# Counting edges from the permuted tiles with one 16-bit product a tile, and two waits of TensorE moved ahead of the aggregation

### What is the reference?

```python
C = 0.5 * (cos(edge_length * PI / 10) + 1) * (edge_length <= 10) * (edge_length >= 0)
for l in range(6):
    W = ssp(edge_attr @ mlp_w1[l] + mlp_b1[l]) @ mlp_w2[l] + mlp_b2[l]    # ssp(x) = softplus(x) - log 2
    W = W * C[:, None]
    xf = h @ conv_w1[l]
    agg = segment_sum(xf[src] * W, dst, 2500)
    h = h + (ssp(agg @ conv_w2[l] + conv_b2[l]) @ lin_w[l] + lin_b[l])
```

```python
for l in range(3):
    agg = segment_sum(h[src], dst, 2500)
    z = (1 + eps[l]) * h + agg
    h = relu(z @ W1[l] + b1[l]) @ W2[l] + b2[l]
```

### Which lines change?

The counting now takes the permuted tiles. Their sources lie in one block of 125, so one product of 128 x 128 in bf16 counts a tile: `src_hot` (source within the block) times `dst_hot` (target within the window of 128), into one of the two halves of `ps_pair`. Each tile is added by itself, 128 elements, to the plane of its block, at an address that VectorE works out from `block_i` and `pbase_i` once for four tiles (`count_places`). The source within the block is kept from the records in a new table `plocal`, one more copy for each group of the preparation. The twelve tiles have one step each, 3 to 14; TensorE counts a step later, and VectorE adds in that step. TensorE waits for the addition of tile q-2.

There is no plane of totals any more, so `sum_counts` sums over the 20 blocks; `turn` and `sums` of the second network follow the blocks of 125 nodes.

TensorE's waits for the attribute tile and for `ssp_done` of a step's attribute product stand ahead of the aggregation of the step before (but for step 0). `log_done` is one semaphore instead of four. The tables grow from 704 to 792 columns.

```diff
-NCOL = N + WIN
+NCOL = -(-(N + PWIN) // F) * F
...
-COUNT_STEP = [4, 4, 5, 6, 7, 8, 9, 10, 11, 12, 13, 13]
+COUNT_STEP = list(range(3, 15))
...
-        counts = sb("counts", [P, NB + 1, NCOL], bf16)
+        counts = sb("counts", [P, BLOCKS, NCOL], bf16)
+        flat_counts = counts[:, :, :].rearrange("p b n -> p (b n)")
...
-        src_low = sb("src_low", [P, NG * TPG], i16)
-        src_pair = sb("src_pair", [P, NG * TPG], i16)
-        low_hot = sb("low_hot", [P, 2, LOW], bf16)
-        pair_hot = sb("pair_hot", [P, 2, NB * WIN], bf16)
-        upper = low_hot[:, 0, :]
-        dst_hot = sb("dst_hot", [P, 2, TPG, WIN], bf16)
+        src_hot = sb("src_hot", [P, TPG, P], bf16)
+        dst_hot = sb("dst_hot", [P, TPG, PWIN], bf16)
+        upper = sb("upper", [P, P], bf16)
         ones_mat = sb("ones_mat", [P, P], bf16)
         still = sb("still", [P, 1], bf16)
         rel_count = sb("rel_count", [P, BT])
-        low_count = sb("low_count", [P, BT])
-        pair_count = sb("pair_count", [P, BT])
-        in_window = sb("in_window", [P, 3, BT])
+        local_count = sb("local_count", [P, BT])
...
-        mm1_done, log_done, ssp_done = (slot_sems(s) for s in ("mm1_", "log_", "ssp_"))
+        mm1_done, ssp_done = (slot_sems(s) for s in ("mm1_", "ssp_"))
+        log_done = sem("log_done")
...
-        count_added = sem("count_added")
+        count_added = slot_sems("count_added", TPG)
...
                 uses.wait_count(tile_hot[t], j)
-                if t == 0:
-                    uses.wait_count(count_added, j - 1)
-                for first in range(0, NB * WIN, 512):
-                    end = min(first + 512, NB * WIN)
-                    pe.matmul(ps_c[:, first:end], low_hot[:, q % 2, :], pair_hot[:, q % 2, first:end],
-                              start=(t == 0), stop=(t == TPG - 1), skip_group_check=True)
-                pe.matmul(ps_c[t * WIN:(t + 1) * WIN, NB * WIN:(NB + 1) * WIN], ones_mat[:, 0:WIN], dst_hot[:, j % 2, t, :],
-                          start=False, stop=(t == TPG - 1), skip_group_check=True).then_inc(tile_counted[t], 1)
-
+                uses.wait_count(count_added[(q - 2) % TPG], (q - 2) // TPG)
+                pe.matmul(ps_t[q % 2][:, 0:PWIN], src_hot[:, t, :], dst_hot[:, t, :],
+                          start=True, stop=True).then_inc(tile_counted[t], 1)
...
                         for i in range(U):
-                            uses.wait_attr(i)
-                            uses.wait(ssp_done, i - 2)
+                            if i == 0:
+                                uses.wait_attr(i)
+                                uses.wait(ssp_done, i - 2)
                             pe.matmul(ps_h[i % 2][:, :], edge_w[0:G1, EW_W1:EW_W1 + F], attr[:, i % AS, :],
...
                                 count_tile(uses, q)
+                            if i + 1 < U:
+                                uses.wait_attr(i + 1)
+                                uses.wait(ssp_done, i - 1)
                             if i >= 4:
                                 aggregate(uses, i - 4)
...
-                pe.matmul(ps_turn[c % 2][:, 0:nodes_in(c)], ones_mat[:, :], counts[:, NB, c * CH:c * CH + nodes_in(c)],
-                          start=True, stop=True).then_inc(total_summed, 1)
+                for b in range(BLOCKS):
+                    mm = pe.matmul(ps_turn[c % 2][:, 0:nodes_in(c)], ones_mat[:, :], counts[:, b, c * CH:c * CH + nodes_in(c)],
+                                   start=(b == 0), stop=(b == BLOCKS - 1))
+                mm.then_inc(total_summed, 1)
...
-                for j in range(CH // P):
-                    mm = pe.matmul(ps_turn[c % 2][:, j * P:(j + 1) * P], hT[:, c * CH + j * P:c * CH + (j + 1) * P],
+                for j in range(PIECE):
+                    mm = pe.matmul(ps_turn[c % 2][:, j * P:(j + 1) * P], hT[:, (c * PIECE + j) * BLK:(c * PIECE + j) * BLK + P],
...
-                    mm = pe.matmul(ps_t[c % 2][:, 0:nodes_in(c)], parts[r][:, b * P:(b + 1) * P],
-                                   counts[:, b, c * CH:c * CH + nodes_in(c)], start=first, stop=last)
+                    mm = pe.matmul(ps_t[c % 2][:, 0:nodes_in(c)], parts[r][0:BLK, b * P:(b + 1) * P],
+                                   counts[0:BLK, b, c * CH:c * CH + nodes_in(c)], start=first, stop=last)
...
-            steps.did(dve.tensor_scalar(src_part, src_all, LOW - 1, None, ALU.bitwise_and))
-            steps.sync()
-            steps.did(dve.tensor_copy(src_low[:, :], src_part))
-            steps.sync()
-            steps.did(dve.tensor_scalar(src_part, src_all, LOW.bit_length() - 1, None, ALU.arith_shift_right))
-            steps.sync()
-            steps.did(dve.tensor_scalar(src_pair[:, :], src_part, float(WIN), 1.0, ALU.mult, ALU.add))
+            dve.memset(block_i[:, PAD + PT:PAD + NG * TPG], 0.0)
+            dve.memset(prel[:, PT:NG * TPG], -1.0)
+            dve.memset(plocal[:, PT:NG * TPG], 0.0)
+            dve.memset(pbase_kept[:, PT:NG * TPG], float(N))
+            dve.memset(src_hot[:, :, :], 0.0)
...
                 dve.tensor_copy(cut_read[:, g * TPG:(g + 1) * TPG], read_back[:, g % 3, :, COL_CUT])
+                dve.tensor_copy(plocal[:, g * TPG:(g + 1) * TPG], read_back[:, g % 3, :, COL_LOCAL])
...
-                rel_in, below, inside = (in_window[:, j, :] for j in range(3))
-                dve.tensor_copy(rel_count[:, :], rel[:, bass.ds(b * BT, BT)]).then_inc(count_slices, 1)
-                dve.tensor_copy(low_count[:, :], src_low[:, bass.ds(b * BT, BT)]).then_inc(count_slices, 1)
-                dve.tensor_copy(pair_count[:, :], src_pair[:, bass.ds(b * BT, BT)]).then_inc(count_slices, 1)
-                dve.wait_ge(count_slices, n * 8 + 3)
-                dve.tensor_scalar(rel_in, rel_count[:, :], win_now[:, 0:1], None, ALU.subtract).then_inc(count_slices, 1)
-                dve.wait_ge(count_slices, n * 8 + 4)
-                dve.tensor_scalar(below, rel_in, float(WIN), None, ALU.is_lt).then_inc(count_slices, 1)
-                dve.tensor_tensor(pair_count[:, :], pair_count[:, :], rel_in, ALU.add).then_inc(count_slices, 1)
-                dve.wait_ge(count_slices, n * 8 + 6)
-                dve.scalar_tensor_tensor(out=inside, in0=rel_in, scalar=0.0, in1=below, op0=ALU.is_ge, op1=ALU.mult
-                                         ).then_inc(count_slices, 1)
-                dve.wait_ge(count_slices, n * 8 + 7)
-                dve.tensor_tensor(pair_count[:, :], pair_count[:, :], inside, ALU.mult).then_inc(count_slices, 1)
+                dve.tensor_copy(rel_count[:, :], prel[:, bass.ds(b * BT, BT)]).then_inc(count_slices, 1)
+                dve.tensor_copy(local_count[:, :], plocal[:, bass.ds(b * BT, BT)]).then_inc(count_slices, 1)
 
             def count_hot(uses, q, n):
 
                 if q == 0:
-                    dve.wait_ge(count_slices, n * 8 + 8)
-                before = q - 2
-                uses.wait_count(tile_counted[before % TPG], before // TPG)
-                if q % TPG == 0:
-                    win, dst = windows_of(rel_count, q, TPG)
-                    dve.tensor_tensor(dst_hot[:, q // TPG % 2, :, :], win, dst, ALU.is_equal)
-                dve.tensor_scalar(low_hot[:, q % 2, :], iota[:, 0:LOW], low_count[:, q:q + 1], None, ALU.is_equal)
-                dve.tensor_scalar(pair_hot[:, q % 2, :], iota[:, 1:NB * WIN + 1], pair_count[:, q:q + 1], None,
-                                  ALU.is_equal).then_inc(tile_hot[q % TPG], 1)
-
-            def add_counts(uses, j, b):
-                start = load_start(mybir.EngineType.DVE, base_i, b * BG + (j + LEAD), START_MAX)
-                window = counts[:, :, bass.ds(start, WIN)]
-                uses.wait_count(tile_counted[TPG - 1], j)
-                uses.wait_count(count_added, j - 1)
-                dve.tensor_tensor(window, window, ps_c.rearrange("p (b w) -> p b w", w=WIN), ALU.add
-                                  ).then_inc(count_added, 1)
+                    dve.wait_ge(count_slices, n * 2 + 2)
+                uses.wait_count(tile_counted[q % TPG], q // TPG - 1)
+                dve.tensor_scalar(src_hot[:, q % TPG, 0:BLK], iota[:, 0:BLK], local_count[:, q:q + 1], None, ALU.is_equal)
+                dve.tensor_scalar(dst_hot[:, q % TPG, :], pwin_now[:, :], rel_count[:, q:q + 1], None, ALU.is_equal
+                                  ).then_inc(tile_hot[q % TPG], 1)
+
+            def count_places(j, b):
+                at = b * BT + (j * TPG + PAD)
+                columns = load_starts(mybir.EngineType.DVE, pbase_i, at, START_MAX)
+                blocks = load_starts(mybir.EngineType.DVE, block_i, at, (BLOCKS - 1) * F)
+                return [dve.snap(blocks[t] * (NCOL // F) + columns[t]) for t in range(TPG)]
+
+            def add_count(uses, q, place):
+                window = flat_counts[:, bass.ds(place, PWIN)]
+                uses.wait_count(tile_counted[q % TPG], q // TPG)
+                uses.wait_count(count_added[(q - 1) % TPG], (q - 1) // TPG)
```

(58 more changed lines are left out.)

10 lines of the change are left out of this document (5 added, 5 removed).

### What does the profiler show before the change?

The page is one execution under the profiler, slowest core; times in us unless marked ns, Lnnn a source line. Parts: engine busy times, 40 slices in busy tenths (PEclk is TensorE's granted clock), DMA queues, the critical chain, the costliest instruction groups (busy, mean ns, idle before and its releaser), DMA issues.

```text
span 6499.5 us, 130502 instructions
## 1 busy us (share of the span) xinstructions
PE 5331.1 (82%) x34529; PEld 4194.0 (65%) x34530; DVE 3774.4 (58%) x10468; ACT 2761.8 (42%) x4801; POOL 4028.7 (62%) x5030
## 2 busy tenths in 40 slices
PE   1043648999989989989999899998999889998989
PEld 0043637777767777767777677776777767777744
DVE  7321324666666666666666666666666666666632
ACT  0021314445445444445444444444454445444422
POOL 5777762666656666656666566665666656666600
PEclk5576879999999999999999999999999999999999
DMA  8265956333333333233333333333333333333300
GB/s 323 74 222 192 301 173 219 108 106 105 103 103 107 106 105 104 94 112 108 105 106 103 104 106 104 105 101 107 104 108 106 103 99 111 104 106 103 98 15 9
DMA packets 430774, 775.66 MB, mean 119 GB/s; under 512 B 55098, under 2 KB 115972, under 8 KB 427348
## 3 DMA queue, kind: packets, MB, share of 16 engines
q1 hardware_dynamic: 388108, 728.55, 35.0%
q0 software_dynamic: 20640, 34.39, 1.6%
q10 hardware_dynamic: 21928, 11.64, 0.6%
HBM read 605.57 MB, written 168.79 MB: 119 GB/s over the span
## 4 chain that ended last, share of the span: by engine, by line
PE 66%; POOL 9%; issue 9%; DVE 8%; DVEq 5%; DMA 2%; ACT 1%; SPq 1%; ACTq 0%; POOLq 0%
PE ps_a L709 16%; PE ps_h L795 13%; PE ps_a L689 13%; PE ps_w L699 12%; POOL permuted L574 9%; PE ps_pair L721 4%; DVE aggT L1460 3%; PE ps_pair L908 3%; DVE counts L1524 2%; DVEq L341 2%; PE ps_pair L723 1%; DVEq L336 1%; DVEq L430 1%; DVE hid L1599 1%; DMA hid<-permuted 0%
## 5 line engine op out<-in xcount | busy, mean ns | idle before, releaser
L592 POOL TENSOR_SCALAR phot<-pwin_now,prel_now,pcut_now 128x128 f32<-128x128 f32 x4224 | 3315.9, 800 | 1632.9 <-PE ps_a L709 1601.0
L1460 DVE TENSOR_TENSOR aggT<-aggT,ps_a 128x128 f32 x4224 | 1219.0, 289 | 1155.3 <-PE ps_a L709 598.2
L689 PEld LDWEIGHTS ps_a<-hi_mid,buffers 128*128 128x128 f32 x8448 | 1157.6, 199 | 573.0 <-issue 569.8
L1077 ACT ACTIVATE xc<-ps_h 128x512 f32<-128x512 f32 x1056 | 630.3, 597 | 2108.8 <-PE ps_h L795 2093.6
L709 PE MATMUL ps_a<-phot,ex_msg 128*128 128x128 f32 x8448 | 1267.4, 296 | 184.0 <-DVE aggT L1460 183.8
L709 PEld LDWEIGHTS ps_a<-phot,ex_msg 128*128 128x128 f32 x8448 | 1082.8, 201 | 229.8 <-issue 120.5
L795 PE MATMUL ps_h<-buffers,edge_w 112*128 112x512 f32 x2112 | 1181.2, 643 | 11.1 <-DVE hid L1599 9.7
L689 PE MATMUL ps_a<-hi_mid,buffers 128*128 x8448 | 1162.4, 282 | 3.5 <-DMA hi_mid<-node_table 3.5
L699 PE MATMUL ps_w<-edge_w,hid 128*128 128x128 f32 x8448 | 1121.1, 276 | 1.3 <-ACT ps_w L1041 1.1
L1599 DVE SCALAR_TENSOR_TENSOR hid<-xc,ps_h 128x512 f32<-128x512 f32 x1056 | 724.2, 686 | 539.8 <-PE ps_w L699 508.4
L699 PEld LDWEIGHTS ps_w<-edge_w,hid 128*128 128x128 f32 x8448 | 1035.1, 193 | 2.1 <-issue 2.1
(11 more groups left out here) (243 smaller groups left out, 3175.4 us busy)
## 6 DMA issues: line engine op xcount, KB each, us to landing
buffers<-src_select SPq DMA_DIRECT2D x1056, 256.0 KB, 2.7
buffers<-attr_permuted SPq DMA_DIRECT2D x1056, 224.0 KB, 2.8
hid<-permuted SPq DMA_DIRECT2D x176, 208.0 KB, 4.4
counts<-in_rec SPq DMA_DIRECT2D x19, 1404.0 KB, 9.5
permuted<-aggT SPq DMA_DIRECT2D x26, 944.0 KB, 26.6
src_select<-ex_msg SPq DMA_DIRECT2D x88, 256.0 KB
src_select<-buffers SPq DMA_DIRECT2D x88, 256.0 KB
attr_permuted<-ex_msg SPq DMA_DIRECT2D x88, 224.0 KB
```

The source lines that it names most:

```text
L592: op = pool.tensor_scalar(phot[:, u % 2, t, :], pwin_now[:, :], prel_now[:, u * TPG + t:u * TPG + t + 1], pcut_now[:, u * TPG + t:u * TPG ...
L689: mm = pe.matmul(ps_g[:, t * F:(t + 1) * F], select[:, u % AS, t * P:(t + 1) * P], table[:, bass.ds(starts[t], F)], start=True, stop=True)
L1077: act.activation(xc[:, u % 2, :], ps_h[u % 2][:, :], ACT.Exp).then_inc(exp_done, 1)
L1460: dve.tensor_tensor(window, window, ps_a[:, t * PWIN:(t + 1) * PWIN], ALU.add).then_inc(part_added[t] if t < TPG - 1 else add_done[u % M], 1)
```

### How long did it take before?

| | us |
|---|---|
| median of 3 runs | 6492.66 |
| lowest, highest | 6480.39, 6500.86 |
| the profiled execution | 6501.15 |
| its span | 6499.5 |
| preparation | about 0 to 1070 |
| edge loop, six layers | about 1070 to 6190 |
| layer norms and second network | about 6190 to 6499.5 |

### What happened to the run time?

Change in run time: -9.3%.

The kernel after takes 5891.08 us (median of 4 runs, 5882.78 to 5894.77) against 6489.33 of the kernel before: ratio 0.9075, 95% interval 0.9057 to 0.9093. It is faster, inside the range of 5560 to 5930, but 181 us above the forecast of 5710 and outside its own range of 5630 to 5800.

What follows compares the result with a forecast made beforehand. TensorE was taken as the bound; iterations of 74.4 us become 62.0, 796 us less over 66. 6501 - 796 + 20 + 1 = 5726, forecast 5710 after adjusting to the median and rounding; own range 5630 to 5800, wide range 5560 to 5930.

Steps and rivals of the forecast that it cites:

- The count product: TensorE's one 128-column product per counted tile instead of three: 0.22 us added (0.15 to 0.33), 4.3 us saved an iteration.
- The stall on L1524: TensorE's two waits an iteration for VectorE's addition of four tiles' counts: 7.96 us, clock loss included, all to go.
- DVE in a normal counting step: Two hots and one addition (0.3 us) between hid and the aggT additions, which start about T + 1.4: in time.
- Rival 2: VectorE becomes the bound in counting steps, 4.0 us against TensorE's 3.76: 190 us more, 5900; chance 13%.
- The places: count_places on VectorE in steps 4, 8 and 12 makes aggT 0.6 us late each time: 1.8 us an iteration.
- Rival 1: The register work of count_places is hidden: 1.8 us less an iteration, 119 us in all, 5590; chance 12%.
- The head: TensorE's 1.23 us wait for aggT at an iteration's start becomes about 0.5 (0 to 1.23).
- The stall at step 3: TensorE's 0.95 us wait for VectorE's aggT additions in step 3 goes (ends 0 and 0.95).
- Iterations with chunk work, cold ones: 22 us set against the loop's saving: eighteen iterations with chunk work (7 us) and iterations that start cold.
- Outside the loop: Sum over all counts takes 20 matmuls per chunk instead of one: +20 us; third small copy in turning records: +1.
- rival 4: VectorE's hots wait for GpSimd's phot operations on the shared port, 0.8 us late every counting step: 6310; chance 9%.
- Rival 3: Each 0.6 us stall lowers TensorE's clock as the 2.17 us ones did: 358 us, 6070; chance 8%.

Runs made afterwards that it cites:

- the table: Kernel after with count_places' places worked out once a pass into their own table: 5865.3 us; with 48 more DVE instructions ahead of the layer loop, 5550.8 us.
- after_49_again: Kernel after with 49 more DVE instructions (semaphore increments nobody waits for) ahead of the layer loop, repeated as a base: 5616.9 us, ratio 0.8651 to the kernel before.

### Why was the prediction right and where it failed?

- *The count product, 0.22 an addition (bounds 0.15 to 0.33).* A counting step costs 3.65 - 3.54 = 0.11. In the steps without a wait L706 starts 0.06 behind L715, and the group behind it is 0.05 longer than in a clean step. 12 x 0.11 = 1.3 instead of 2.6; my lower bound was too high, since I had kept for one product the 0.10 by which the group behind three had grown.
- *The stall on L1524, 7.96.* Gone, with its clock loss, as said: PE waits for no count addition.
- *DVE in a normal counting step, L1456 in time.* Right. L706 has no wait in the counting step from 2660.50 to 2664.15. Rival 2 did not come.
- *The places, 0.6 three times.* 4.02 - 3.65 = 0.37, of which the profile shows 0.19 as a wait. 1.1 instead of 1.8. The registers cost DVE 0.35 + 0.41 of idle time, less than my 0.9 + 0.4 to 0.8; in the trace two of the three loads of this step run beside hid and the hots. Two sizes were off and partly made up for each other: L1456 starts at T + 2.10 (2657.84 - 2655.74), not T + 2.7 to 3.0, and PE would have begun the aggregation at 2659.18 (0.06 behind L715), T + 3.44 and not T + 3.86, so that L1456 had to start by T + 1.75 (3.44 - 1.55 - 0.14) and not by T + 2.2. Rival 1 was worth 119 in the prediction; its price, measured with the table, is 65.
- *The head, 0.5.* Without the fetches 4.29 - 3.54 = 0.75. **With them it is 5.31 (8.85 - 3.54), and 0.63 of clock behind it. This is the step that failed:** "the 0.85 of L1524 and its own load become one addition of 0.3: the 1.23 stall becomes about 0.5". I had counted what DVE does at the head and not what its loop weighs: 31 more instructions executed an iteration (329 before, 360 after), each cheap, which with the place of the loop pushed it into a fourth piece of code.
- *The stall at step 3, 0.95.* Gone, as said: in an iteration without fetches PE has waits over 0.05 us only at the head (0.32) and behind the three steps with the places (0.16 to 0.20).
- *New iteration, 62.0.* GpSimd's L604 marks the iterations. Its starts, first and last of four, in after_49_again:

```profile
L604 POOL COPY prel_now<-prel x4: 237/237/238, 2553.7 to 2733.3; 128x64 f32 x4
```

  and first and last of three in the kernel after:

```profile
L604 POOL COPY prel_now<-prel x3: 238/238/238, 2649.5 to 2779.3; 128x64 f32 x3
```

  179.6 / 3 = 59.9 without fetches, and by parts 56.64 + 12 x 0.11 + 3 x 0.37 + 0.75 = 59.8. After: 129.8 / 2 = 64.9. Before: 74.41.
- *Iterations with chunk work, cold ones: 22.* The ten intervals between the starts of the iterations of the second layer sum to 755.6 us before, 11.6 more than 10 x 74.4; in after_49_again to 619.1, 21.1 more than 10 x 59.8. 9.5 in each of six layers is 57.
- *Outside the loop, +20 for the sum.* 19.8. The first iteration starts at 1069.0 us before and at 1069.6 after, so the preparation stayed where it was; the copy alone wasn't measured.
- *The waits moved, 0; the port shared with GpSimd (rival 4).* Zero for the waits, as said. Rival 4 did not come as a cost: the phot operations take 796 ns against 800, and DVE's additions 282. But the two engines do touch. In the kernel after, 99 of the 1584 hot operations take over 0.33 us (src_hot 0.37 on average instead of 0.25, dst_hot 0.46 instead of 0.28), each of them beside a running phot operation. So something of the rule of "SBUF — State Buffer" of the Trainium skill shows in 6% of the hots, at most 0.2 us each time and never a whole phot operation of 0.80; 467 other hots overlap a phot operation and take no longer, and the rest run where none does.
- *Rival 3, the clock.* It was right in kind for another stall: behind 4.00 us the granted clock is 0.75, while behind the 0.19 of the places L787 takes 1.02, as in a clean step. The loop without fetches stands at 1.00 (2480 to 2980).
- *The range.* 5560 to 5930 was said to hold rivals 1 and 2 with the bounds of the count product. It does not: rival 2 with the upper one is 5900 + 87 = 5987, rival 1 with the lower one 5590 - 55 = 5535.

The account: 5710, + 274 for the fetches (5891.1 - 5616.9), - 145 for an iteration of 59.8 instead of 62.0, + 35 for the chunk iterations, is 5874; 17 of the 5891 stay without a name. The fetches come at 60 heads (the first iteration of a layer has its own). The ten intervals of the second layer are 4.0 to 5.0 us longer in the kernel after than in after_49_again, together 46.4, and six layers of that are 278. That the range held the time is luck in part: the unforeseen loss of 274 was held by rival 2, which has another cause, and by parts that I had priced too high. The signs that were to show me wrong were too coarse for the 4.0 us at the head: ordinary iterations of 64.9 us are under the 66, the ten intervals of the second layer with their chunk work average 66.5, and the granted clock of 2480 to 2980 is 0.96, above the 0.95.

### What carries over to other kernels?

When a change adds instructions to a loop of an engine, count the loop and look at the instruction packets of the profile: a loop that is fetched anew shows as issue time behind its branch (3.45 us here), and no busy time hints at it. Before a tuned kernel is compared with a changed one, put the loop of the changed one at a few other places; here 49 idle instructions were worth 274 us, nearly half of what the change itself had brought. Keep a loop that is near the limit short (values worked out once and kept in a table), so that there are more places at which it fits: by the count 384 - 372 + 1 = 13 for the loop with the table instead of 7. One fitting place of each was run.

### What did the hardware show that I had not expected?

- DVE's code comes in packets of 8 KB (3.03 MB in 371). A loop of 378 instructions ran without fetches at one place and with 5 packets in each of 60 iterations (371 - 71 = 300) at places 12 later, 13 earlier and 49 earlier. Packets also start where the loop passes from one piece into the next (behind 48, 180 and 304 in the kernel after). That a piece is asked for ahead, so that four are held while three are used, fits all runs and the packets' times, but was not tested by itself.
- From the missed branch to the load behind it (L427) DVE takes 4.05 us (2697.34 to 2701.39), without a miss 0.39 (2601.59 to 2601.98). PE feels all of the 3.7 between them at the head (4.00 - 0.32).
- The kernel before stood at such a fitting place: 16 instructions more cost it 4.5%.
- A bf16 product of 128 columns among f32 groups costs TensorE 0.11 us, twice the 0.054 of its columns' rate.
